# Accumulators shared by two heads, and a gate product of 113 rows with the last 16 rows added apart

## What was changed

A turn of the loop accumulates its two heads into the same two banks: the second head's values stand 16 columns further right in their 32, so that its rows lie 16 partitions further down. The accumulators are copied out, normalised and stored once per turn. Behind the loop both heads of the last turn (16 rows per batch) are normalised by transposes and stay where they are, at partition 32b of one tile. The gate takes a main product of 113 rows, 112 of the 14 early heads and one of ones against the bias; the last 16 rows are added by products of their own, one per batch and tile, from partitions 32b on, after the main products of four pairs, one pair of each batch. The gate has six banks in turn where it had four. The filling products (`keep_warm`) are gone, VectorE's work on the fp8 weights stands between the gate's pairs, the tiles go through gate, norm and linear layer in the order of pairs, and each stretch of output is stored by two DMAs.

```diff
-            return [(vst[p][:, :, :], 0.0), (vst[p][:, :, HD:HD + 1], 1.0)]
+            return [(vst[p][:, :, :], 0.0), (vst[p][:, :, ROW2 * p + HD:ROW2 * p + HD + 1], 1.0)]
...
-                    if t == 0:
-                        eng.wait_ge(o_ready[c], i * 2 + (p + 1))
+                    if t == 0 and p == 0:
+                        eng.wait_ge(o_ready[c], i + 1)
...
-                                          start=(t == 0), stop=(t == TB - 1))
+                                          start=(t == 0 and p == 0), stop=(t == TB - 1 and p == 1))
...
                                 with eng.If(i > 0):
...
-                                    copy_half(eng, 1, 1).then_inc(o_ready[1], 1)
-                            if b == 0 and g == GPH + LAG - 1:
...
-                                copy_half(eng, 0, 1).then_inc(o_ready[1], 1)
+                                    copy_half(eng, 1).then_inc(o_ready[1], 1)
...
-                keep_warm(4)
+                def gate_main(i):
+                    b, o = i % B, i // B
+                    if i < B:
+                        eng.wait_ge(num_in[b], 32)
+                    if i >= len(RING):
+                        eng.wait_ge(prod_ready, i - len(RING) + 1)
+                    for m in range(PAIR):
+                        t = PAIR * o + m
+                        eng.matmul(gate_ps(i)[:, m * 2 * D:(m + 1) * 2 * D], num[b][0:EARLY + 1, t * P:(t + 1) * P],
+                                   wgate[:, :], start=(m == 0), stop=True, skip_group_check=True)
+                def gate_last(o):
+                    for m in range(PAIR):
+                        t = PAIR * o + m
+                        for b in range(B):
+                            rows = slice(32 * b, 32 * b + 2 * HD)
+                            last = eng.matmul(gate_ps(B * o + b)[:, m * 2 * D:(m + 1) * 2 * D],
+                                              last_rows[rows, t * P:(t + 1) * P], wlast[rows, :],
+                                              start=False, stop=True, skip_group_check=True)
+                            if m == PAIR - 1:
+                                last.then_inc(gated, 1)
+                gate_main(0)
                 eng.wait_ge(lastT_ready, 1)
                 for n in range(TB):
...
-                keep_warm(6)
-                spread_scale(5, 0)
-                keep_warm(WARM_GATE)
-                eng.wait_ge(bg_out, 32)
...
+                for i in range(1, B):
+                    gate_main(i)
+                for c in range(2):
+                    eng.wait_ge(last_ready[c], 1)
+                gate_last(0)
+                spread_scale(1, 0)
...
-                for j in range(NP):
-                    gate_products(j)
-                    if j - 10 == LN_LAST[0]:
-                        turn(0)
-                for g in range(1, NLN - 1):
+                for o in range(1, NP // B):
+                    for b in range(B):
+                        gate_main(B * o + b)
+                    gate_last(o)
+                for g in range(0, NLN - 1):
                     turn(g)
...
+                    if 1 <= j <= 3:
+                        weights(j - 1)
...
+                for m in range(PAIR):
+                    eng.dma_start(out_t[o, m][:, bs, :], x_pairs[:, o, m, bs, :]).then_inc(out_stored, 16)
```

More of the change, by code:

```diff
@@ L61 @@
 ROW = 64
+ROW2 = 16
+EARLY = (H - 2) * HD
 def attention_block(nc, io, out):
@@ L113, in attention_block @@
         pbuf = sb("pbuf", [P, 8, S], F32)
-        dc = [sb(f"dc{p}", [P, B * S // P], F32) for p in range(2)]
+        dcs = sb("dcs", [P, 2, B * S // P], F32)
+        dc = [dcs[:, p, :] for p in range(2)]
         rd = sb("rd", [P, S], F32)
         o_sbs = sb("o_sbs", [P, 2, S], F32)
-        o_sb = [o_sbs[:, p, :] for p in range(2)]
+        o_sb = o_sbs[:, 0, :]
         big = pbuf[:, :, :].rearrange("p a c -> p (a c)")
@@ L217, in attention_block @@
         o_ready = [sem(f"o_ready{c}") for c in range(2)]
-        o_stored = [sem(f"o_stored{p}") for p in range(2)]
+        o_stored = sem("o_stored")
         g_row = sem("g_row")
@@ L285, in attention_block @@
         NEG1_PAIR = float(np.array([-1.0, -1.0], np.float16).view(np.float32)[0])
-        FIRST = 4
+        FIRST = 3
         def minus_rows(p):
@@ L341, in _ @@
                 load_keys(eng, 3, (16, 24), LAST)
-                eng.wait_ge(consts_in, 64)
+                eng.wait_ge(consts_in, 16 * 9)
                 eng.wait_ge(m_out, 16)
@@ L759, in attention_block @@
         sd_ready = sem("sd_ready")
-        den_in = [sem(f"den_in{p}") for p in range(2)]
-        inv_ready = [sem(f"inv_ready{p}") for p in range(2)]
-        inv_out = [sem(f"inv_out{p}") for p in range(2)]
+        den_in = sem("den_in")
+        inv_ready = sem("inv_ready")
+        inv_out = sem("inv_out")
         rd_in = sem("rd_in")
@@ L801, in attention_block, with send_denominators, spread_inverses @@
         num = [num_all[:, cols(b)] for b in range(B)]
[L802 to L813, removed]
+        def send_denominators(eng):
+            for p in range(2):
+                eng.dma_start(dc[p], o_sb[ROW2 * p + HD:P:32, :]).then_inc(den_in, 16)
+        def spread_inverses(eng):
+            for p in range(2):
+                for b in range(B):
+                    r = r_dram[p, b]
+                    r0 = 32 * b + ROW2 * p
+                    eng.dma_start(rd[r0:r0 + HD, :],
+                                  bass.AP(tensor=r.tensor, offset=r.offset, ap=[[0, HD], [1, S]])).then_inc(rd_in, 16)
         with nc.Block() as block:
@@ L824, in load, with normalise_and_store @@
                     load_maxima(eng, h, p, head_in[p])
[L826 to L839, removed]
+                def normalise_and_store(pair, before):
+                    settled(eng, inv_ready, before + 1)
+                    for p in range(2):
+                        eng.dma_start(r_dram[p].rearrange("b (j c) -> (b j) c", c=B * S // P), dc[p])\
+                           .then_inc(inv_out, 16)
+                    settled(eng, inv_out, before * 32 + 32)
+                    spread_inverses(eng)
+                    settled(eng, o_norm, before + 1)
+                    for p in range(2):
+                        h = in_range(pair * 2 + p)
+                        for b in range(B):
+                            r0 = 32 * b + ROW2 * p
+                            eng.dma_start(o_dram[b][h], o_sb[r0:r0 + HD, :]).then_inc(o_stored, 16)
                 eng.wait_ge(first_in, 16 * 16)
@@ L867, in _ @@
                         eng.wait_ge(vst_in, H)
-                        eng.wait_ge(o_stored[0], 16 * B * NH2)
-                        eng.wait_ge(o_stored[1], 16 * B * NH2)
+                        eng.wait_ge(o_stored, 16 * 2 * B * NH2)
                         for b in range(B):
                             eng.dma_start(num[b][0:EARLY, :], o_dram[b, 0:H - 2]).then_inc(num_in[b], 16)
[L872 to L880, removed]
+                            eng.dma_start(num[b][EARLY:EARLY + 1, :], rd[HD + 1:HD + 2, :]).then_inc(num_in[b], 16)
             @block.gpsimd
@@ L955, in products @@
                                           slot(g, b)[:, c * HALF:(c + 1) * HALF],
-                                          start=(t == 0), stop=(t == TB - 1))
+                                          start=(t == 0 and p == 0), stop=(t == TB - 1 and p == 1))
                     if c == 1:
                         last.then_inc(groups_done, 1)
-                    elif t == TB - 1:
+                    elif t == TB - 1 and p == 1:
                         last.then_inc(half_done, 1)
@@ L1000, in _ @@
                                 with eng.If(i > 0):
-                                    eng.wait_ge(half_done, i * 2)
-                                    eng.wait_ge(o_stored[1], i * (16 * B))
-                                    copy_half(eng, 1, 0).then_inc(o_ready[0], 1)
-                            if b == 0 and g == GPH + LAG - 1:
-                                eng.wait_ge(half_done, i * 2 + 1)
-                                eng.wait_ge(o_stored[0], i * (16 * B) + 16 * B)
-                                copy_half(eng, 0, 0).then_inc(o_ready[0], 1)
+                                    eng.wait_ge(half_done, i)
+                                    eng.wait_ge(o_stored, i * (16 * 2 * B))
+                                    copy_half(eng, 0).then_inc(o_ready[0], 1)
                         if g == RECIPROCAL:
                             with eng.If(i > 0):
[L1013 to L1027, removed]
+                                eng.wait_ge(den_in, i * 32)
+                                eng.reciprocal(dcs[:, :, :], dcs[:, :, :]).then_inc(inv_ready, 1)
+                eng.wait_ge(half_done, NH2)
+                eng.wait_ge(o_stored, NH2 * 16 * 2 * B)
+                copy_half(eng, 0).then_inc(o_ready[0], 1)
             @block.scalar
@@ L1049, in _ @@
```

(135 more changed lines are left out.)

79 lines of the change are left out of this document (31 added, 48 removed).

## What the kernel has to compute

```python
# B, S, D = 4, 1024, 128; 16 heads of 8 columns
n = layernorm(x)
k, v, q = split(n @ w_in, 3)                       # then by heads
scores = q @ k.T / sqrt(8) + bias_h[i - j]         # bias_h: 21 Gaussians per head
out = softmax(scores) @ v                          # heads side by side again: S x 128 per batch
a, g = split(out @ w_gate + b_gate, 2)
x = x + a * sigmoid(g)
x = x + fp8_linear(layernorm(x))                   # x and weight quantised by their maxima, 128 x 128
```

## The kernel as it stood

| what | value |
|---|---|
| median of 3 runs | 617.87 us (616.51 to 618.18) |
| the profiled execution, and its span | 615.97 us, 614.1 us |
| PE, DVE, ACT, POOL busy | 573.1, 551.1, 552.4, 91.0 us |
| exponentials of L1037 (two buffers) and L1045 (two) | 192 + 192 at 1.27 and 1.28 us; 64 + 64 at 1.24 and 1.23 us |
| copies out of the accumulators by ACT, L778 | 16, mean 0.81 us, 0.86 us for most |
| gate products, L1239 | 64 records, 18.1 us |

### One profiled run, no edit

One profiled execution on the slowest core, in us unless ns is written; L12 is line 12 of the kernel. 1 busy time (PEld: TensorE's weight loads), 2 busy tenths in 40 slices (PEclk: granted clock), 3 DMA queues, 4 the chain that ended last, 5 costly groups with the idle time before them and its releaser, 6 DMA issues.

```text
span 614.1 us, 12743 instructions
## 1 busy us (share of the span) xinstructions
PE 573.1 (93%) x4022; PEld 156.0 (25%) x4022; DVE 551.1 (90%) x687; ACT 552.4 (90%) x615; POOL 91.0 (15%) x93
## 2 busy tenths in 40 slices
PE   8980999999999999999999999999999999999945
PEld 3640122222222222222222222222222222225532
DVE  8960899999999999999999999999999999984885
ACT  5860999999999999999999999999999999983475
POOL 5361200101010101010101010101010101012630
PEclk9996799999999999999999999999999999999968
DMA  7344603141424141414141414141414141400004
GB/s 181 138 101 142 192 21 109 54 121 48 121 47 125 43 123 45 128 41 125 43 134 40 124 40 133 36 131 39 134 35 129 39 136 35 129 11 18 1 0 138
DMA packets 29483, 52.63 MB, mean 86 GB/s; under 512 B 9437, under 2 KB 20698, under 8 KB 28506
## 3 DMA queue, kind: packets, MB, share of 16 engines
q1 hardware_dynamic: 27560, 51.83, 30.3%
q10 hardware_dynamic: 1906, 0.60, 0.4%
HBM read 42.35 MB, written 9.16 MB: 84 GB/s over the span
## 4 chain that ended last, share of the span: by engine, by line
ACT 43%; issue 37%; PE 9%; DMA 4%; DVE 3%; SPq 2%; ACTq 1%; DVEq 0%
ACT pbuf L1037 18%; ACT split L1037 17%; ACT pbuf L1045 3%; PE ps L1239 3%; ACT split L1045 2%; DMA gl_scratch<-gvl 2%; SPq L302 1%; DMA amp<-in_L_attn_amplitudes 1%; PE ps L578 1%; PE ps L586 1%; PE ps L1234 1%; PE ps L954 1%; PE ps L929 1%; ACT o_sbs L778 1%; ACTq L1036 1%
## 5 line engine op out<-in xcount | busy, mean ns | idle before, releaser
L988 DVE TENSOR_TENSOR pbuf<-ps,t 128x1024 f32<-128x1024 f32 x192 | 230.1, 1217 | 18.4 <-PE ps L929 14.4
L988 DVE TENSOR_TENSOR split<-ps,t 128x1024 f32<-128x1024 f32 x192 | 231.8, 1223 | 13.4 <-PE ps L929 8.0
L1037 ACT ACTIVATE pbuf<-pbuf 128x1024 f32<-128x1024 f32 x192 | 207.8, 1270 | 14.8 <-DVE pbuf L988 14.6
L1037 ACT ACTIVATE split<-split 128x1024 f32<-128x1024 f32 x192 | 203.2, 1279 | 0.9 <-DVE split L988 0.9
L929 PE MATMUL ps<-qb,kb 33*128 33x512 f16 x1024 | 184.0, 390 | 20.3 <-SPq L843 13.3
L954 PE MATMUL ps<-pbuf,vst 128*32 128x512 f32 x1024 | 137.0, 607 | 0.0
L954 PE MATMUL ps<-split,vst 128*32 128x512 f32 x1024 | 136.0, 604 | 1.0 <-ACT split L1045 1.0
L929 PEld LDWEIGHTS ps<-qb,kb 33*128 33x128 f16 x1024 | 48.6, 93 | 307.0 <-DVE pbuf L988 113.9
L938 PE MATMUL ps<-t64s,ident 128*64 128x512 f16 x512 | 80.5, 395 | 0.0
L1045 ACT ACTIVATE split<-ps 128x1024 f32<-128x1024 f32 x64 | 79.2, 1238 | 0.0
L1045 ACT ACTIVATE pbuf<-ps 128x1024 f32<-128x1024 f32 x64 | 78.9, 1233 | 0.0
(11 more groups left out here) (150 smaller groups left out, 321.4 us busy)
## 6 DMA issues: line engine op xcount, KB each, us to landing
t<-g_scratch SPq DMA_DIRECT2D x16, 960.0 KB
kb<-k_scratch SPq DMA_DIRECT2D x120, 64.0 KB
t64s<-gh_scratch SPq DMA_DIRECT2D x16, 248.0 KB
t64s<-gl_scratch SPq DMA_DIRECT2D x16, 248.0 KB
qb<-q_scratch SPq DMA_DIRECT2D x60, 64.0 KB
x_sb<-in_L_attn_x SPq DMA_DIRECT2D x4, 512.0 KB, 7.7
q_scratch<-split SPq DMA_DIRECT2D x8, 256.0 KB, 2.8
k_scratch<-split SPq DMA_DIRECT2D x8, 256.0 KB, 3.0
```

The costliest lines, as they stand in the source:

```text
L988: eng.tensor_tensor(slot(g, b), banks(unit(k), 2), t128[p][:, t * P:t * P + S], ALU.add).then_inc(z_ready, 1)
L1037: eng.activation(buf, buf, ACT.Exp).then_inc(p_ready, 1)
```

## Measured

Faster: a run takes 0.96% less time than it did.

The changed kernel takes 611.47 us (median of 4 runs, 611.17 to 611.91), the kernel before 617.76 us (also of 4). The ratio is 0.9904, with a 95% interval of 0.989 to 0.9918: faster by 6.3 us. Its profiled execution took 611.27 us, with a span of 609.5 us.

A forecast was written before the change was run, and what follows sets the result against it. ScalarE was taken to set the attention loop's pace, with VectorE busy later. Loop 3.8 us plus gate and norm 2.5 minus stores 0.3 gave 6.0 us, so 611.9 us, between 608.5 and 615.0; faster 0.92.

The forecast's parts named there:

- 0.47 us for each copy: Attention loop: a ScalarE accumulator copy costs 4.22 against 3.75 us per group; 8 x 0.47 = 3.8 us gained.
- the rest of the handover: Attention loop: VectorE copies, reciprocals and the GpSimd products that go with them have slack and give nothing more.
- The small products run side by side: Gate: four 16-row products cost about 0.25 us a pair together, a pair some 1.25 us; otherwise about 619 us.
- the bias product: Gate on TensorE: counted as 0.38 of the 1.36 us that a pair of tiles cost before.
- the gate and second norm: Behind the loop: 2.5 us gained together, most of TensorE's gain lost to busy VectorE and weight steps in its loop.
- The first sigmoid: Start of the gate: the DMA wait goes, three pairs of main products replace it; only about 0.8 us sooner.
- TensorE's last products of the gate: End of the gate: cheaper pairs make the last pair ready about 6 us sooner, most of it not kept.
- The steps on the fp8 weights: Gate: VectorE's weight steps, 1.6 us, move into its loop there.
- Two stores for each stretch of output: End of the kernel: two stores instead of one cost 0.3 us.
- The way to the other side: Gate: without filling products the clock halves, 16 x 1.13 us products take twice as long, about 625 us; slower overall 0.04.

## Review

### Why the prediction was right

**The outcome.** 611.9 us was forecast, between 608.5 and 615.0; 611.47 us was measured, 6.3 us faster than before (ratio 0.9904). The main cause is ScalarE's time in the attention loop: the loop became 3.9 us shorter (475.81 to 471.91 us in the traces, from ScalarE's first undisturbed group to its last exponential), since eight of its copies of 128x512 out of the accumulators are gone. With such a copy put back on ScalarE alone, in each of the eight turns, with other data and nobody waiting for it, the kernel took 615.96 us and its loop 476.05 us.

**A copy costs its distance from start to start, not its duration.** The forecast took 0.47 us for each copy from two groups of the kernel before, 4.22 and 3.75 us long, and not the 0.86 us that a copy's row shows; 8 x 0.47 = 3.8 us against 3.9 measured. The page ScalarE: Activation LUTs of the Trainium skill (section What ACT_TABLE_LOAD costs) has 186 ns + 0.833 ns for each element for an instruction without pointer operands, and an overlap of some 93 ns between neighbours; by that page of the Trainium skill it is an estimate of 0.52 us for 512 elements. The trace agrees with 0.52 us for the copy put back, which reads SBUF; the kernel's own copies, which read PSUM, took a little less, 0.47 to 0.48 us.

**That the rest of the handover had slack** was nearly right. With VectorE's copy and TensorE's wait put back, and no ScalarE copy, the kernel took 612.2 us; the loop grew by 0.63 us in eight turns, a sixth of what ScalarE's copies cost. The reciprocals and GpSimd's products, of which half went as well, were not put back; ScalarE's copies alone (8 x 0.47) make 3.8 of the loop's 3.9 us, so little is left for these.

**The small products run side by side,** as the forecast took as the likelier case: eight of them take 1.07 us where eight main products of the same 256 columns take 3.66 us, 3.4 times as long. A pair costs TensorE 1.18 us (1.25 forecast, 1.36 to 1.38 before). One term of that was read wrongly: the bias product, which went, was credited with the 0.38 us of its row, but it cost 0.30 to 0.32 us from start to start. The main products made up for it, with 0.92 us a pair (3.66 / 4) where they had 1.06. The page TensorE: Matmul & The Clock Gate of the Trainium skill (Part 3, Measured speedup vs the span model) has 3.07 times for four products in 32-row parts, of 32 rows and 512 columns; the trace agrees in kind, with 3.4 for 16 rows and 256 columns.

**The step that was sized wrong is the gate and second norm: 2.5 us forecast, 1.58 us measured.** The first sigmoid came 0.70 us sooner (0.8 forecast). TensorE's last products of the gate begin 6.9 us sooner, counted from the last exponential (about 6 forecast), but the maximum behind the norm only 1.58 us sooner. The forecast said that most is lost because VectorE is busy later on, and put no sum behind its 2.5 us. That named one half of the path. The other half is GpSimd, which raises the variances to the power of -1/2 in between, and VectorE waits for it. The powers show it: from the first sigmoid to the start of the first power it took 10.20 us before and 9.34 after, and from then on nothing changed: first to second power 6.18 and 6.17 us, second to third 7.31 and 7.31, third power to the maximum 8.77 and 8.76. So what TensorE saves is worth something only up to the first power, about 10 us into the gate. In the kernel before, the profile names no wait of VectorE for a power, and the chain that ended last runs along TensorE's gate products until 581.5 us. The rows point to the same path there (first power before, then after; L1459 and L1453 are VectorE's shift, L1462 and L1456 its normalisation):

```profile
571.59 1.67 POOL L1179 TENSOR_TENSOR st<-st,minus_half 128x8 f32<-128x8 f32 x1
...
573.22 1.40 POOL L1171 TENSOR_TENSOR x_sb<-x_sb,pbuf 128x256 f32<-128x256 f32 x2
573.56 0.41 DVE L1459 SCALAR_TENSOR_TENSOR shift<-mv,st 128x8 f32<-128x8 f32 x1
...
573.89 1.07 DVE L1462 TENSOR_SCALAR split<-x_sb,mv,st 128x128 f32<-128x128 f32 x2
```

```profile
566.98 1.67 POOL L1161 TENSOR_TENSOR st<-st,minus_half 128x8 f32<-128x8 f32 x1
...
568.61 1.41 POOL L1153 TENSOR_TENSOR x_sb<-x_sb,pbuf 128x256 f32<-128x256 f32 x2
568.68 0.68 DVE L1453 SCALAR_TENSOR_TENSOR shift<-mv,st 128x8 f32<-128x8 f32 x1 [0.25 <-POOL st L1161]
569.28 1.07 DVE L1456 TENSOR_SCALAR split<-x_sb,mv,st 128x128 f32<-128x128 f32 x2
```

The shift starts at different distances behind the power (1.97 and 1.70 us), but the normalisation starts 2.30 us behind it in both, 0.67 us after GpSimd's next sum began; for the second and third powers it is 2.30 to 2.31 and 0.66 to 0.68 us in both kernels. Why the shift lasts until the sum beside it is nearly done (0.72 us for each of the two sums), no run tests.

Ahead of the first power VectorE has taken TensorE's place: it is busy for 8.68 of the 9.34 us, where it was for 5.61 of 10.20. The steps on the fp8 weights stand there now. They were put at 1.6 us, took 1.70 us ahead of the gate before, and take 2.58 us of the chain that ended last: four of the seven run beside a GpSimd sum and take 0.36, 0.65, 0.64 and 0.55 us where they took 0.23, 0.23, 0.29 and 0.20, and the other three take what they did. No run took the steps out, so how much of the missing 0.9 us is theirs stays open.

The additions agree with VectorE and GpSimd in turn. With each power taken twice (7.0 us of work on GpSimd) the stretch from the first sigmoid to the maximum grew by 5.59 us, and the kernel took 617.32 us. With 3.2 us more for VectorE that stretch grew by 0.95 us, as about half of the work went into VectorE's idle time. With a product of zeros more for each pair on TensorE, whose last products then began 2.26 us later (0.67 of it ahead of the first sigmoid), it grew by 0.76 us.

**Two stores for each stretch of output** were put at 0.3 us; the last issue to the end of the span took 4.41 us before and 4.43 after, so they cost nothing that shows.

**The way to the other side did not come.** It was that, without the filling products, the granted clock falls ahead of the gate and the gate's products take twice as long. Its price of about 625 us doesn't follow from its terms: 18.1 us more (16 x 1.13) and the loop's 3.8 us less make 632 us. The windows after (stretch, length, busy us by engine, granted clock, DMA):

```profile
550.00:573.00 23.00, 21.61 (x149) 16.73 (x149) 16.55 (x67) 8.87 (x23) 9.88 (x14) 1.00 0.00 1
...
580.00:590.00 10.00, 3.57 (x16) 2.75 (x16) 8.35 (x31) 5.97 (x12) 5.37 (x8) 0.50 0.00 0
```

TensorE has the full 2.4 GHz (1.00) through the gate, where it is busy 21.61 of 23 us. The half (0.50, 1.2 GHz) comes later, in 580 to 590 and already from 576 on, after TensorE was done with the gate and ran nothing from 574 to 578, and eight transposes of the norm then take 1.94 us, not 1.09 as at 572.88. Since the distances between the powers are the same as before, that cost nothing.

**What the terms leave over.** 3.90 + 1.58 - 0.02 is 5.5 us, and the medians lie 6.3 us apart, with an interval of 5.1 to 6.8 us by the ratio. The rest is not an effect that was shown: the start of the loop differs between executions (73.7 to 75.3 us in eight traces), and a second execution of the kernel before had a start 1.14 us longer and a linear layer with stores 0.38 us longer than the first. That the total came within 0.4 us of the forecast is in part luck: the gate's term was 0.9 us too high, the stores' 0.3 us too high the other way, and this remainder fell in between.

### What to carry to other kernels

Where an engine's instructions stand back to back, take the worth of one from the distance between two equal groups, with and without it, not from its row. Before a faster engine is credited, look for a later instruction that both versions have and compare distances from there on: here the gate's products ended 6.9 us sooner, and from GpSimd's first power on all distances were the same. VectorE's busy share of 8.84 in 10 us doesn't make it the only pace; adding a known amount of work to one engine at a time showed which of three held the stage (from the first sigmoid to the maximum 0.76 us for 2.6 us of products on TensorE, 0.95 for 3.2 us on VectorE, 5.59 for 7.0 us on GpSimd).

### What was not expected

- A power of 128x8 elements on GpSimd takes 1.67 us and one of 128x4 1.06 to 1.15 us, while a GpSimd sum of 128x256 takes 0.72 us. Few elements, but the longest single instruction on the path between gate and linear layer.
- Near the start of the loop ScalarE waits twice for VectorE, by a different amount in each execution: the two waits add up to between 0.94 us (first profile of the kernel before) and 2.26 us (with an extra statistics instruction for each pair of the gate, which stands far behind them). What lies behind them was not followed.
- The linear layer can take longer in one execution of the same kernel: from the maximum behind the second norm to the first output sum 9.61 us in the first profile of the kernel before and 10.12 us in the second. The mean granted clock of these stretches is 0.57 and 0.53.
- With a product of zeros more for each pair on TensorE the times form two groups, 611.6 to 612.2 and 614.2 to 615.2 us; the profiled execution belongs to the lower. What makes the upper one was not found.
